# Latent attention: each chunk's first value products, issued one unit later

**Trace summary.** One profiled execution on the slowest core, in us unless ns is written; L12 is line 12 of the kernel. 1 busy time (PEld: TensorE's weight loads), 2 busy tenths in 40 slices (PEclk: granted clock), 3 DMA queues, 4 the chain that ended last, 5 costly groups with the idle time before them and its releaser, 6 DMA issues.

```text
span 2568.5 us, 60715 instructions; the slowest of 8 cores (2541.1 to 2568.5 us)
## 1 busy us (share of the span) xinstructions
PE 2313.0 (90%) x19184; PEld 1211.8 (47%) x19184; DVE 1600.6 (62%) x4113; ACT 1810.4 (70%) x2452; POOL 472.5 (18%) x543
## 2 busy tenths in 40 slices
PE   5888898888888988869799999999999977999998
PEld 2445555555555555545344444444444433444443
DVE  5856777677766776645455666457777757354452
ACT  3569999999999999979254445578888754445445
POOL 3310000000000000000242334111111114544440
PEclk9999999999999999989899999999999987999999
DMA  9410000000000000091376455558888998445452
GB/s 232 121 27 8 12 8 12 8 10 10 10 9 9 10 9 11 10 180 48 72 143 163 128 145 151 157 89 145 142 143 143 155 125 165 115 124 138 132 125 83
DMA packets 450912, 226.70 MB, mean 88 GB/s; under 512 B 402992, under 2 KB 420272, under 8 KB 450480
## 3 DMA queue, kind: packets, MB, share of 16 engines
q1 hardware_dynamic: 444272, 200.79, 35.6%
q0 software_dynamic: 6336, 22.02, 5.2%
HBM read 91.42 MB, written 58.72 MB: 58 GB/s over the span
## 4 chain that ended last, share of the span: by engine, by line
PE 66%; DVE 10%; issue 8%; DMA 6%; ACT 5%; SPq 2%; POOL 1%; DVEq 0%; ACTq 0%; POOLq 0%
PE psum L749 13%; PE psum L898 8%; PE psum L811 7%; PE psum L842 7%; PE psum L832 7%; PE psum L773 7%; PE psum L893 5%; ACT pt L1007 5%; PE psum L919 2%; PE psum L697 2%; PE psum L854 2%; PE psum L821 2%; PE psum L944 1%; PE psum L669 1%; DMA xr<-x 1%
## 5 line engine op out<-in xcount | busy, mean ns | idle before, releaser
L1007 ACT ACTIVATE pt<-psum 128x1024 bf16<-128x1024 f32 (+1 forms) x1088 | 991.5, 1063 | 82.2 <-PE psum L749 71.3
L749 PE MATMUL psum<-QB,KB 128*128 128x512 bf16 (+2 forms) x2176 | 635.7, 372 | 66.4 <-ACT pt L1007 15.8
L1025 ACT ACTIVATE hid<-psum,b_s 128x512 bf16<-128x512 f32 x512 | 352.3, 689 | 359.4 <-PE psum L832 349.9
L773 PEld LDWEIGHTS psum<-VB,pt 128*128 128x128 bf16 x8448 | 401.3, 97 | 331.7 <-issue 133.7
L773 PE MATMUL psum<-VB,pt 128*128 128x65 bf16 x8448 | 448.1, 193 | 72.2 <-DVE atn L1192 70.0
L1218 DVE TENSOR_SCALAR pt<-pt 128x1024 bf16<-128x1024 bf16 x896 | 364.4, 424 | 235.4 <-ACT pt L1007 230.7
L1327 DVE CUSTOM_DVE_ANT_0 psum<-psum,swab_s 128x384 f32<-128x384 f32 (+2 forms) x512 | 270.4, 570 | 145.4 <-PE psum L919 103.4
L1096 ACT ACTIVATE pq<-psum,nmx 128x384 bf16<-128x384 f32 (+2 forms) x512 | 270.4, 571 | 126.3 <-DVE nmx L1327 107.2
L832 PE MATMUL psum<-pl,W_v 128*128 128x512 bf16 x1024 | 304.2, 379 | 2.2 <-DVE pl L1276 2.2
L842 PE MATMUL psum<-hid,W_u 128*128 128x512 bf16 x1024 | 304.2, 379 | 1.9 <-ACT q L1035 1.4
L749 PEld LDWEIGHTS psum<-QB,KB 128*128 128x128 bf16 x2176 | 147.9, 97 | 144.1 <-issue 124.9
(11 more groups left out here) (106 smaller groups left out, 2609.2 us busy)
## 6 DMA issues: line engine op xcount, KB each, us to landing
xa<-x SPq DMA_DIRECT2D x32, 512.0 KB, 8.5
xr<-x SPq DMA_DIRECT2D x32, 512.0 KB, 6.4
x2D<-xr SPq DMA_DIRECT2D x32, 512.0 KB, 2.8
out<-xr SPq DMA_DIRECT2D x32, 512.0 KB, 2.7
xr<-x2D SPq DMA_DIRECT2D x28, 512.0 KB, 5.7
aD<-atn SPq DMA_DIRECT2D x64, 128.0 KB, 2.0
xnD<-xb SPq DMA_DIRECT2D x32, 256.0 KB, 2.1
aD<-atq SPq DMA_DIRECT2D x32, 256.0 KB, 3.0
```

Source lines behind the costliest of these rows:

```text
L749: ins = e.matmul(bank(b, o, 512), KB[s][h][:, u * 128:u * 128 + 128], QB[s][h][:, c * 512 + o:c * 512 + 512], start=True, stop=(u != 4 * c ...
L773: ins = e.matmul(bank(4 + t // 2, o, o + 65), pt[(g - LAG) % 10][:, h * 512 + col * 128:h * 512 + col * 128 + 128], VB[p // 2 % 2][:, vk + ...
L1007: e.activation(out=pt[g % 10][:].rearrange("p (h j) -> p h j", h=2)[:, :, o:512], in_=psum[:, SLOT[g] * 512:SLOT[g] * 512 + 1024] .rearran ...
L1025: e.activation(out=hid[j % 4][:], in_=bank(j % 3), func=AF.Gelu_apprx_tanh, bias=b1r[:, i:i + 1]).then_inc(sem["h_sb"], 1)
```

**Timings so far.**

| | before |
|---|---|
| time, median of 3 runs | 2567.75 us (2563.09 to 2583.64) |
| the profiled execution's own time | 2570.46 us |
| its span, slowest core (core 1) | 2568.5 us (all cores: 2541.1 to 2568.5) |
| TensorE matmuls busy | 2313.0 us, 90% |
| ScalarE busy | 1810.4 us, 70% |
| VectorE busy | 1600.6 us, 62% |
| GpSimd busy | 472.5 us, 18% |
| exp, L1007 | x1088, 991.5 us, mean 1063 ns |
| scores, L749 | x2176, 635.7 us |
| value products, L773 | x8448, 448.1 us |

**Computes.**

```python
x = x + attn_a(layernorm(x), ...)      # latent attention: the change acts here
x = x + ffn(layernorm(x), ...)         # low-rank feed-forward, 1024-256-4096-256-1024
x = x + attn_b(layernorm(x), ...)      # sliding window of 256
x = x + ffn(layernorm(x), ...)

def attn_a(x, ...):
    c_q, c_kv = x @ W_DQ, x @ W_DKV    # 256 wide
    Q = concat(c_q @ W_UQ, rope(c_q @ W_QR))
    K = concat(c_kv @ W_UK, rope(x @ W_KR))
    V = c_kv @ W_UV
    scores = where(causal, clip(Q @ K.T, -80, 80), -inf)
    return (softmax(scores / sqrt(96)) @ V) @ W_O
```

**Change tried.** The value products of unit v were issued in iteration v + 4. Now a list says in which iteration a unit's products are issued: v + 4 as before, but v + 5 for the first unit of a chunk (u == 0), except the very first of all. In iteration v + 4 of such a unit no value products are issued, and in iteration v + 5 those of the first and of the second unit follow one another, behind the scores of that iteration. The order of the products among themselves is as before, and so are all waits and signals.

```diff
--- before.py
+++ after.py
@@ -378,6 +378,9 @@
         GP = G // NP
         LAG = 4
         AHEAD = 1
+        PV = [[] for g in range(G + LAG + 1)]
+        for v, (p, c, u, nk) in enumerate(A2U):
+            PV[v + LAG + (u == 0 and v > 0)].append(v)
         SLOT, SIDE, turn = [], {}, 0
         for g in range(G):
             SLOT.append((0, 2, 6)[turn % 3])
@@ -752,10 +755,10 @@
                             ins = e.matmul(bank(b, 0, 128), KB[s][h][:, (u + 2) * 128:(u + 2) * 128 + 128],
                                            QB[s][h][:, c * 512 + 384:c * 512 + 512], start=False, stop=True)
                     ins.then_inc(sem["sc_ps"], 1)
-                if g >= LAG:
-                    p, c, u, nk = A2U[g - LAG]
+                for v in PV[g]:
+                    p, c, u, nk = A2U[v]
                     n = p * NC + c
-                    e.wait_ge(sem["pt_rdy"], g - LAG + 1)
+                    e.wait_ge(sem["pt_rdy"], v + 1)
                     if u == 0:
                         if p < 2:
                             e.wait_ge(sem["v0_sb"], 2 * (c + 1))
@@ -771,7 +774,7 @@
                         for h in range(2):
                             o = t % 2 * 132 + h * 65
                             ins = e.matmul(bank(4 + t // 2, o, o + 65),
-                                           pt[(g - LAG) % 10][:, h * 512 + col * 128:h * 512 + col * 128 + 128],
+                                           pt[v % 10][:, h * 512 + col * 128:h * 512 + col * 128 + 128],
                                            VB[p // 2 % 2][:, vk + h * 127:vk + h * 127 + 65],
                                            start=(u == 0 and t % 2 == 0 and h == 0),
                                            stop=(h == 1 and ((t == 1 and u == 4 * c + 1)
```

**Outcome.** The kernel now needs 1.5% less time.

The ratio of the changed kernel's time to the time of the kernel before is 0.9845, with a 95% interval of 0.9801 to 0.9889: about 40 us faster (0.0155 x 2574), between 29 and 51. The medians of all executions (2639.73 us after, 2574.45 us before) don't show it, because four of the six executions of the changed kernel had one die at a lower clock; the ratio leaves those out and so rests on two of its executions, 2528.62 and 2529.09 us.

A forecast was written before the change was run, and what follows sets the result against it. ScalarE's exponentials were taken to bound the attention stage, starving when TensorE waits for VectorE's divisions. Winning 65% of 49.1 us of idle time, 32 us, gave 2567.75 - 32 = 2536 us, range 2518 to 2562.

The forecast's parts named there:

- Who sets the pace: Latent attention stage: ScalarE's exponentials set the pace, busy all of 15.00 us without a chunk end; TensorE follows close behind.
- Nothing is added: Chunk ends: no work added; feared burst of eight more matmuls starving ScalarE 0.44 us at 56 ends, 2593 us; slower 0.05.
- The long wait stays: Attention stage: TensorE's 12.9 us wait for the division and its twin, ScalarE's 13.2 us, both stay.
- The size: ScalarE's idle time between 200 and 1150 us: 62.3 - 13.2 = 49.1 us winnable, 65% of it won, 32 us.
- What the wait adds up with: Chunk ends: division wait 0.61 us and side projections 1.02 us together exceed TensorE's lead, so ScalarE stands 0.44 us.
- a wait alone is absorbed: Last head pair, without side projections: past a chunk's end ScalarE stays busy 15.00 of 15.00 us despite the wait.

**Why the prediction was right, and where it was off.**

**The main cause.** The kernel became faster because TensorE stands less at the start of each chunk, where it has to wait until VectorE has divided the accumulators of the chunk before. TensorE's waits there fell from 70.1 to 34.5 us on core 7, of which some 13 us are one wait that both kernels have, and the stage (from the first exponential to the last) became 34.9 us shorter. Two runs show that it is the wait and not the order: with the new order and the old wait put back the ratio was 1.0006 (0.9982 to 1.003), and with the old order and the release some 0.5 us earlier it was 0.9896 (0.9827 to 0.9965), with a stage nearly as short as the change's (1032.5 and 1031.8 us on core 7). The granted clock is not the cause: over the stage it was 0.98 before and 0.99 after on core 7, but four cores of the kernel before were granted 0.99 too, and their stage took 1063.6 to 1065.4 us, against 1028.4 to 1035.9 us on the eight cores of the changed kernel.

**Who sets the pace: right.** The prediction took ScalarE's exponentials as the limit and counted the gain in ScalarE's idle time. Busy time of exp stayed at 991.5 and 989.7 us, and idle time ahead of it fell from 82.2 to 48.8 us, 33.4 us less, which is nearly all of the stage's 34.9 us.

**Nothing is added: right.** The prediction feared that two units' value products in a row, ahead of the next scores, might starve ScalarE. The burst was seen (16 matmuls in 0.65 us) and starved nobody where the timeline was read: ScalarE ran 28 exponentials without a gap across it.

**The long wait stays: right.** The prediction took one wait of about 13 us as untouched by the change. It is 13.2 us on ScalarE before and 13.4 us after. It stands in the last pair, where VectorE can't divide until a store of the attention output is through. Before, then after:

```profile
DVE atn L1192 <- DMA aD<-atn: 14.7, 2, 13.3
```

```profile
DVE atn L1195 <- DMA aD<-atn: 17.5, 3, 13.9
```

In both kernels GpSimd begins to issue the next stages' weight loads (512 KB each) some 22 us ahead of the end of this wait. Whether they hold up the store was not tried. This wait is the largest single gap that is left in the stage.

**The size: right in sum, with two terms off that offset each other, which is luck.** The prediction took 49.1 us of ScalarE's idle time as its base, without the long wait, and won back 65% of it, 32 us. Between 200 and 1150 us those 49.1 us fell to 22.9, which is 53%. But that base counts only waits that end with one line, inside that window. All idle time ahead of the exponentials, without the long wait, was 82.2 - 13.2 = 69.0 us and became 48.8 - 13.4 = 35.4 us, 33.6 us less. Of the 69.0 us, 5.4 us stand ahead of the stage's first exponential in both kernels, so 33.6 of 63.6 us went, 53% again. The share was too high and the base too low. The ratio of 0.9845 means 40 us, the stage accounts for 35; the few us that are left lie within the ratio's interval, and no run takes them apart.

**What the wait adds up with: only partly right.** This is the step that failed. The prediction said that a wait alone is absorbed, and that the wait (0.61 us) and TensorE's own projections (1.02 us) together exceed TensorE's lead over ScalarE. ScalarE stood 0.44 us there, which would make the lead about 0.61 + 1.02 - 0.44 = 1.19 us, an estimate; with the projections halved (0.61 + 0.51 = 1.12 us) nothing would be left of the cost, nor of the change's effect at such a place. Over five head pairs in the middle of the stage the effect fell only from 25.1 to 20.6 us when TensorE's time for the projections was halved. Halving VectorE's evacuations of those projections lowered it to 16.4 us, and by itself, in the old order, shortened the five pairs by 24.7 us. So VectorE's evacuations were a partner that the sum of wait and projection left out. VectorE evacuates projections, clamps and divides in one queue, and its lateness costs in two places: at the division (37.0 us of TensorE's waits in the five pairs) and at giving back the score slot that a projection borrowed (16.3 us). Halving the evacuations ended the second kind and took 5.6 us off the first; the change took 24.8 us off the first and left the second. The halving took more time from VectorE (41.1 us) than the other took from TensorE (23.5 us); for each microsecond taken the two weakened the change about equally (0.21 and 0.19 us). The changed kernel's timeline shows both places in the middle of a pair:

```profile
703.98 0.69 DVE L1147 TENSOR_TENSOR QB<-psum,tab_s 128x512 bf16<-128x512 f32 x1
...
704.82 0.59 PE L752 MATMUL psum<-QB,KB 128*128 128x512 bf16 x2 [0.71 <-DVE QB L1147]
...
705.56 10.42 ACT L1010 ACTIVATE pt<-psum 128x1024 bf16<-128x1024 f32 x11 [0.29 <-PE psum L752]
...
706.69 0.42 DVE L1195 TENSOR_TENSOR atn<-psum,reca 128x256 bf16<-128x256 f32 x1
...
707.26 0.53 PE L776 MATMUL psum<-VB,pt 128*128 128x65 bf16 x12 [0.64 <-DVE atn L1195]
```

TensorE's scores wait 0.71 us for the evacuation, and ScalarE stands 0.29 us. The wait for the division behind it, 0.64 us, costs ScalarE nothing: it runs 11 exponentials across it.

That a wait alone is absorbed was right for short ones only. In the last pair, which has no projections, four waits of at most 0.7 us left ScalarE standing for 0.2 us in 97 us, but one of 1.21 us, at the end of the pair's first chunk, cost it 0.76 us. How the rest of the effect, which stays with either halving, divides between TensorE, VectorE and such longer waits was not tried; no run halved both.

**Order and buffers.** In the kernel before, 0.61 us spent at one value product delayed the projections and the scores behind it, and ScalarE stood 0.44 us. The Trainium skill, page "PSUM — Partial Sum Buffer", section "Engine vs sequencer instructions", says that matmuls start and complete in program order, and the trace agrees. The gap came of reusing one pair of accumulator banks, and moving eight matmuls behind the next scores took 33.6 us of it away with no buffer more. The Trainium skill, page "Perfetto Trace Analysis", section "Optimization Strategy", reads a gap that repeats on the engine that should be saturated as a possible sign that there are too few buffers. No run here gave the kernel more accumulator banks.

**What to carry to other kernels.**

When one engine issues both the work that feeds the pacing engine and work that waits for a slow release, issue the feed first and let the waiting work trail by one step; the total of the waits on that engine, set beside the idle time of the pacing engine, gives a first estimate of the size (52.5 and 49.1 us here without the long wait, for a gain of 35). A wait costs only what exceeds the lead, so look at what else eats the lead nearby, above all the engine that does the releasing: halving VectorE's evacuations took 24.7 us off five pairs here, the reordering 25.1 us. To tell a wait from an order, put the wait back in the new order.

**What the runs showed of the hardware.**

On VectorE, the time to evacuate 512 columns from PSUM did not depend on the number of partitions. Over the stretch of pairs 2 to 6 of the kernel before, the keys' copies of 64 partitions took 677 and 693 ns, the values' copy of 128 partitions took 686 ns, and the queries' multiplication of 128 partitions 688 ns:

```profile
L1144 DVE TENSOR_TENSOR QB<-psum,tab_s 128x512 bf16<-128x512 f32 x80 | 53.5, 688 | 13.4 <-PE psum L669 12.6
...
L1139 DVE CAST KB<-psum 64x512 bf16<-64x512 f32 x40 | 27.7, 693 | 0.5
L1138 DVE CAST KB<-psum 64x512 bf16<-64x512 f32 x40 | 27.1, 677 | 5.3 <-PE psum L662 5.3
L1210 DVE CAST VB<-psum 128x512 bf16<-128x512 f32 x32 | 21.3, 686 | 7.5 <-PE psum L678 7.5
```

So splitting the keys by head costs a full second pass. With half of the columns the same instructions took 414 to 426 ns, which is more than half:

```profile
L1138 DVE CAST KB<-psum 64x256 bf16<-64x256 f32 x40 | 16.6, 414 | 5.4 <-PE psum L662 5.3
...
L1211 DVE CAST VB<-psum 128x256 bf16<-128x256 f32 x32 | 13.6, 424 | 5.8 <-PE psum L678 5.6
```

VectorE was busy for only 470 of the 664.4 us of the five pairs, and still half of the evacuated columns were worth 24.7 us.
